# One scaling for two layer norms, and constants made beside the query products, at the entry of a cross attention

### Which function is being tuned?

```python
def _layernorm(x, axis=-1, eps=1e-05):
    m = jnp.mean(x, axis=axis, keepdims=True)
    v = jnp.var(x, axis=axis, keepdims=True)
    return (x - m) / jnp.sqrt(v + eps)

def _L1_xattn_ref(x, latents, mask, ln_x_g, ln_x_b, ln_l_g, ln_l_b, Wq, Wkv, Wout, ln_o_g, ln_o_b):
    def layernorm(t, g, b):
        mu = jnp.mean(t, axis=-1, keepdims=True)
        var = jnp.var(t, axis=-1, keepdims=True)
        return (t - mu) * jax.lax.rsqrt(var + EPS) * g + b
    ...
    xn = layernorm(x, ln_x_g, ln_x_b)          # context, 4 x 2048 x 512
    ln = layernorm(latents, ln_l_g, ln_l_b)    # latents, 4 x 128 x 512
    q = ln @ Wq                                # 512 x 1024, 16 heads of 64
    kv = jnp.concatenate((xn, ln), axis=1) @ Wkv
    ...

x = x + _L1_xattn_ref(ctx_1024, _layernorm(x, axis=-1), mask_BxS2_bk0, ...)
```

### Which lines change?

The constants' block and the two normalisations become one normalisation with a single scaling. Since the output of a first normalisation has mean 0 and variance v / (v + eps), both together scale by 1 / sqrt(v (1 + eps) + eps^2); `twice` selects that constant. The small loads and the load of the query weight `wq` are issued in that block, with the gain and bias of the latents first, then `wq`, then what the constants need. The constants and the low part of the latents are made on VectorE in the block of the query products, ahead of the low parts of the queries.

```diff
--- before.py
+++ after.py
@@ -77,7 +77,7 @@
     nc.all_engine_barrier()
 
 
-def layer_norm(nc, g, name, src, z, zT=None, affine=None, loads=(), clear=None):
+def layer_norm(nc, g, name, src, z, zT=None, affine=None, ready=None, twice=False, loads=(), clear=None):
 
 
     with ExitStack() as ctx:
@@ -105,7 +105,12 @@
                     dve.wait_ge(stats_done, b + 1)
                     nc.vector.bn_aggr(mv[:, b, :], stats[:, b, :]).then_inc(moments_done, 1)
                 dve.wait_ge(moments_done, B)
-                nc.vector.tensor_scalar(veps[:], mv[:, :, 1], EPS, None, ALU.add).then_inc(var_done, 1)
+                if twice:
+
+                    nc.vector.tensor_scalar(veps[:], mv[:, :, 1], 1.0 + EPS, EPS * EPS, ALU.mult, ALU.add)\
+                        .then_inc(var_done, 1)
+                else:
+                    nc.vector.tensor_scalar(veps[:], mv[:, :, 1], EPS, None, ALU.add).then_inc(var_done, 1)
                 dve.wait_ge(std_done, 1)
                 nc.vector.reciprocal(rstd[:], std[:]).then_inc(rstd_done, 1)
                 dve.wait_ge(rstd_done, 1)
@@ -113,6 +118,8 @@
                     nc.vector.tensor_scalar(z[:, b, :], src[:, b, :], mv[:, b, 0:1], rstd[:, b:b + 1],
                                             ALU.subtract, ALU.mult).then_inc(z_done, 1)
                 if zT is not None:
+                    if ready is not None:
+                        dve.wait_ge(*ready)
                     for k in (2, 3):
                         dve.wait_ge(turned, k + 1)
                         if affine is None:
@@ -127,6 +134,8 @@
                 act.wait_ge(var_done, 1)
                 nc.scalar.activation(std[:], veps[:], ACT.Sqrt).then_inc(std_done, 1)
                 if zT is not None:
+                    if ready is not None:
+                        act.wait_ge(*ready)
                     for k in (0, 1):
                         act.wait_ge(turned, k + 1)
                         if affine is None:
@@ -1144,35 +1153,15 @@
         with ExitStack() as sub:
             s = Memory(nc, sub, "a1q")
             lT, wq, wq_in = s.sb("lT", [P, KT, D]), s.sb("wq", [P, KT, H * DH]), s.sem("wq_in")
-            with ExitStack() as sub2:
-                s2 = Memory(nc, sub2, "a1n")
-                z1, z2 = s2.sb("z1", [P, B, D]), s2.sb("z2", [P, B, D])
-                gl, bl = s2.sb("gl", [P, KT]), s2.sb("bl", [P, KT])
-                cols, mask8 = s2.sb("cols", [P, 2, KT]), s2.sb("mask8", [P, NCH * NT], U8)
-                loaded, made = s2.sem("loaded"), s2.sem("made")
-                with nc.Block() as block:
-                    @block.sync
-                    def _(sp):
-                        sp.dma_start(gl[:], d["L1x_gl"]).then_inc(loaded, 16)
-                        sp.dma_start(bl[:], d["L1x_bl"]).then_inc(loaded, 16)
-                        sp.dma_start(cols[:, 0, :], d["L1x_gx"]).then_inc(loaded, 16)
-                        sp.dma_start(cols[:, 1, :], d["L1x_bx"]).then_inc(loaded, 16)
-                        sp.dma_start(mask8[:], d["maskcol"]).then_inc(loaded, 16)
-                        sp.wait_ge(loaded, 80)
-
-                    @block.vector
-                    def _(dve):
-                        nc.vector.memset(negones[:], -1.0).then_inc(made, 1)
-                        nc.vector.tensor_tensor(ident2[:], g.identb[:, 0:DH], g.identb[:, DH:P], ALU.add)\
-                            .then_inc(made, 1)
-                        dve.wait_ge(loaded, 80)
-
-                        nc.vector.tensor_scalar(gx[:], cols[:, 0, :], X_SCALE, None, ALU.mult).then_inc(made, 1)
-                        nc.vector.tensor_scalar(bx[:], cols[:, 1, :], X_SCALE, None, ALU.mult).then_inc(made, 1)
-
-                        nc.vector.tensor_scalar(maskc[:], mask8[:], -MASKED, MASKED, ALU.mult, ALU.add).then_inc(made, 1)
-                layer_norm(nc, g, "a1l1", g.x, z1, loads=[(wq[:].rearrange("p k n -> p (k n)"), d["L1x_wq"], wq_in)])
-                layer_norm(nc, g, "a1l2", z1, z2, lT, affine=(gl, bl))
+            z, gl, bl = s.sb("z", [P, B, D]), s.sb("gl", [P, KT]), s.sb("bl", [P, KT])
+            cols, mask8 = s.sb("cols", [P, 2, KT]), s.sb("mask8", [P, NCH * NT], U8)
+            affine_in, cols_in, made = s.sem("affine_in"), s.sem("cols_in"), s.sem("made")
+
+            layer_norm(nc, g, "a1in", g.x, z, lT, affine=(gl, bl), ready=(affine_in, 32), twice=True,
+                       loads=[(gl[:], d["L1x_gl"], affine_in), (bl[:], d["L1x_bl"], affine_in),
+                              (wq[:].rearrange("p k n -> p (k n)"), d["L1x_wq"], wq_in),
+                              (cols[:, 0, :], d["L1x_gx"], cols_in), (cols[:, 1, :], d["L1x_bx"], cols_in),
+                              (mask8[:], d["maskcol"], cols_in)])
 
             qf = s.sb("qf", [P, FT, D])
             product, q_done = s.sem("product"), s.sem("q_done")
@@ -1204,15 +1193,23 @@
 
                 @block.vector
                 def _(dve):
-                    for f in range(FT):
-                        dve.wait_ge(hi_done, f + 1)
-                        nc.vector.tensor_tensor(q_lo[:, :, f, :], qf[:, f, :].rearrange("p (b n) -> p b n", b=B),
-                                                q_hi[:, :, f, :], ALU.subtract).then_inc(lo_done, 1)
+                    nc.vector.memset(negones[:], -1.0).then_inc(made, 1)
+                    nc.vector.tensor_tensor(ident2[:], g.identb[:, 0:DH], g.identb[:, DH:P], ALU.add).then_inc(made, 1)
+                    dve.wait_ge(cols_in, 48)
+
+                    nc.vector.tensor_scalar(gx[:], cols[:, 0, :], X_SCALE, None, ALU.mult).then_inc(made, 1)
+                    nc.vector.tensor_scalar(bx[:], cols[:, 1, :], X_SCALE, None, ALU.mult).then_inc(made, 1)
+
+                    nc.vector.tensor_scalar(maskc[:], mask8[:], -MASKED, MASKED, ALU.mult, ALU.add).then_inc(made, 1)
                     dve.wait_ge(x_hi_done, 1)
                     nc.vector.scalar_tensor_tensor(out=x_lo[0][:].rearrange("p k n -> p (k n)"),
                                                    in0=lT[:].rearrange("p k n -> p (k n)"), scalar=X_SCALE,
                                                    in1=x_hi[0][:].rearrange("p k n -> p (k n)"), op0=ALU.mult,
                                                    op1=ALU.subtract).then_inc(x_lo_done, 1)
+                    for f in range(FT):
+                        dve.wait_ge(hi_done, f + 1)
+                        nc.vector.tensor_tensor(q_lo[:, :, f, :], qf[:, f, :].rearrange("p (b n) -> p b n", b=B),
+                                                q_hi[:, :, f, :], ALU.subtract).then_inc(lo_done, 1)
 
         def mm_keys(out, e, f):
```

### What did one profiled run look like?

One profiled execution on the slowest core, in us unless ns is written; L12 is line 12 of the kernel. 1 busy time (PEld: TensorE's weight loads), 2 busy tenths in 40 slices (PEclk: granted clock), 3 DMA queues, 4 the chain that ended last, 5 costly groups with the idle time before them and its releaser, 6 DMA issues. The chain is left out here.

```text
span 2215.9 us, 44115 instructions
## 1 busy us (share of the span) xinstructions
PE 1968.0 (89%) x17800; PEld 1085.6 (49%) x17800; DVE 1617.4 (73%) x2826; ACT 1004.3 (45%) x1420; POOL 664.5 (30%) x690
## 2 busy tenths in 40 slices
PE   6799999999688375899999999999999999667898
PEld 3355555555345222455555555555555555433643
DVE  4689999999565774587777777777777776635676
ACT  2699899989310332233333333333333333200453
POOL 3344445444210450133333233333333332213000
PEclk9899999999699578999999999999999999988899
DMA  4332333232031301000000000000000000120300
GB/s 144 96 79 73 89 96 81 69 92 58 29 117 55 148 0 38 27 16 22 22 21 22 22 22 22 22 22 22 22 22 22 3 21 2 49 72 0 118 40 19
DMA packets 40138, 106.16 MB, mean 48 GB/s; under 512 B 19328, under 2 KB 21632, under 8 KB 33792
## 3 DMA queue, kind: packets, MB, share of 16 engines
q1 hardware_dynamic: 39936, 103.35, 15.2%
HBM read 75.42 MB, written 1.05 MB: 35 GB/s over the span
## 5 line engine op out<-in xcount | busy, mean ns | idle before, releaser
L1360 POOL TENSOR_SCALAR a1c_p_hi<-a1c_pf 128x512 f16<-128x512 f32 x272 | 201.3, 740 | 666.1 <-ACT a1c_pf L1416 623.7
L365 POOL TENSOR_SCALAR a0c_p_hi<-a0c_r 128x1024 f16<-128x1024 f32 x128 | 154.6, 1208 | 269.0 <-DVE a0c_r L465 266.1
L1385 ACT ACTIVATE a1c_k_hi<-PS 128x512 f16<-128x512 f32 x136 | 81.2, 597 | 326.9 <-PE PS L1222 326.9
L470 DVE TENSOR_TENSOR a0c_p_lo<-a0c_r,a0c_p_hi 128x1024 f16<-128x1024 f32 x128 | 201.3, 1573 | 0.9 <-POOL a0c_p_hi L365 0.9
L1565 DVE TENSOR_TENSOR a1c_p_lo<-a1c_pf,a1c_p_hi 128x512 f16<-128x512 f32 x272 | 197.9, 729 | 4.9 <-POOL a1c_p_hi L1360 4.9
L1392 ACT ACTIVATE a1c_v_hi<-PS 128x512 f16<-128x512 f32 x136 | 81.5, 599 | 259.0 <-PE PS L1232 206.2
L1416 ACT ACTIVATE a1c_pf<-PS,a_maskc 128x512 f32<-128x512 f32 x256 | 174.9, 685 | 48.6 <-PE PS L1727 39.1
L1508 DVE CUSTOM_DVE_ANT_0 a1c_junk<-PS,a1c_maskr 128x512 bf16<-128x512 f32 x256 | 175.9, 687 | 18.4
L465 DVE TENSOR_TENSOR a0c_r<-PS,a0c_r 128x1024 f32<-128x1024 f32 x128 | 155.3, 1213 | 34.2 <-ACT a0c_r L411 34.1
L1483 DVE SCALAR_TENSOR_TENSOR a1c_k_lo<-PS,a1c_k_hi 128x512 f16<-128x512 f32 x136 | 93.8, 690 | 106.8 <-ACT a1c_k_hi L1385 106.8
L1490 DVE SCALAR_TENSOR_TENSOR a1c_v_lo<-PS,a1c_v_hi 128x512 f16<-128x512 f32 x136 | 94.0, 691 | 86.9 <-ACT a1c_v_hi L1392 86.7
(11 more groups left out here) (359 smaller groups left out, 4773.0 us busy)
## 6 DMA issues: line engine op xcount, KB each, us to landing
a_cf<-in_ctxT SPq DMA_DIRECT2D x16, 1024.0 KB, 5.2
a0c_ks<-a0c_k_hi SPq DMA_DIRECT2D x128, 128.0 KB, 2.4
a1c_cf<-in_ctx SPq DMA_DIRECT2D x16, 1024.0 KB, 4.9
a0c_ks<-a0c_k_lo SPq DMA_DIRECT2D x64, 128.0 KB, 2.3
f_w<-in_w SPq DMA_DIRECT2D x4, 1024.0 KB, 8.7
f_w<-in_w SPq DMA_DIRECT2D x1, 4096.0 KB, 19.9
s1q_w<-in_L1a_wT SPq DMA_DIRECT2D x3, 1024.0 KB, 7.7
w_gate_raw<-in_w_gate SPq DMA_DIRECT2D x1, 2816.0 KB, 9.5
```

Source lines behind the costliest of these rows:

```text
L365: nc.gpsimd.tensor_scalar(p_hi[:, u % 4, :], r[:, u % 4, :], 1.0, 0.0, ALU.mult, ALU.add)\
L470: nc.vector.tensor_tensor(p_lo[:, u % 4, :], r[:, u % 4, :], p_hi[:, u % 4, :], ALU.subtract)\
L1360: nc.gpsimd.tensor_scalar(p_hi[:, v % 4, :], pf[:, v % 2, :], 1.0, 0.0, ALU.mult, ALU.add)\
```

### What were the times without the change?

| what | value |
|---|---|
| median of three runs | 2219.57 us |
| the profiled execution's own time | 2217.67 us |
| its span in the profile | 2215.9 us |
| TensorE matmul busy over the span | 1968.0 us, 89% |
| VectorE busy over the span | 1617.4 us, 73% |
| ScalarE busy over the span | 1004.3 us, 45% |
| 828 to 860 us: TensorE / VectorE / ScalarE / GpSimd busy | 8.20 / 19.68 / 3.63 / 7.63 us of 32 |
| 860 to 877 us: the same | 17.00 / 3.46 / 5.92 / 0.00 us of 17 |

### Faster or slower?

New time over old: 0.9941, so faster.

The changed kernel took 2204.4 us (median of five runs, 2200.69 to 2209.15) against 2218.69 us for the kernel before in the same comparison: a ratio of 0.9941, 95% interval 0.9922 to 0.9961. A later comparison gave 2206.33 us against 2216.53 us, ratio 0.9953 (0.9939 to 0.9968). The ratios rest on all runs of a comparison and so differ a little from the quotients of the two medians, 0.9936 and 0.9954. The forecast was 2207.6 us, range 2203.5 to 2211.5.

The account below looks back on a forecast made before the run. The prediction took the kernel there to be bound by a chain running through one engine at a time. Removing 4.03 + 5.68 + 2.28 = 12.0 us from 2219.57 us gave 2207.6 us, range 2203.5 to 2211.5.

Parts of the forecast that it names:

- The constants' block: Attention entry, block making the constants: without it the normalisation's statistics start 4.03 us sooner.
- The second normalisation: Attention entry, before the query products: with one scaling, what followed the second scaling follows the first, 5.68 us less.
- The latents' low part: End of the query products' block: 2.28 us of VectorE moves into its wait for the first query product.
- query products of unchanged length: TensorE in the attention's entry: query products start at 846.1 instead of 855.80 us, shifting together with what follows.
- the extreme way to a slower kernel: Query products: TensorE's clock stays low throughout, their 27.70 us double, the time is 2235 us; chance of slower 0.02.
- The weight's load: Query weight, issued about 837.4, lands at 845.7, some 0.4 us before needed; if slower, up to a microsecond lost.
- The rest shifts together: After the block: first context chunk's load, its statistics and the products shift together and give nothing back.
- The sum of 12.0: Whole entry chain: the three removed pieces, 4.03 + 5.68 + 2.28 us, add up to 12.0 us gained.

### Why was the prediction right, and which of its steps missed?

**The main cause.** The kernel became about 10 us faster, since the entry of this attention, from its first small load to the first context load of the loop, is a chain in which one engine waits for the other, and it got shorter by 10.15 us (51.40 us before, 41.25 us after; 41.28 us in a second trace). Less waiting and less work in that chain is the cause, since each piece that was put back alone brought its own length back (4.1, 5.7 and 2.2 us). The whole kernel's ratios in two comparisons, 0.9941 and 0.9953, are 13 and 10 us of 2217.

**The constants' block.** The prediction took 4.03 us for the block that loads the small vectors and makes the constants; counted from the entry's first instruction, the statistics of the normalisation start 4.09 us sooner. With the block put back alone they started 4.19 us after that instruction, and the rest of the chain up to the query products kept its 9.47 us.

**The second normalisation.** Predicted 5.68 us; the stretch from the statistics to the query products fell from 15.07 to 9.47 us, 5.60 us. With the second normalisation put back alone it was 15.14 us, so nothing had hidden the second one.

**The latents' low part.** This is one VectorE operation of 2.28 us that stood at the end of the query products' block and now stands at its start. Predicted 2.28 us; from the products' end to the loop's first load 2.22 us went. With the low part put back behind the queries' low parts the same stretch had 4.47 us in place of 2.27. In its new place it runs while VectorE waits for the first query product: it ended at 845.6, and VectorE had nothing to do until 848.0.

**The step that missed: query products of unchanged length.** The prediction shifted TensorE's query products whole, 27.70 us long, and named the clock only as the extreme way to a slower kernel, with the lower level held through all of them. What happened lay between. The products took 29.46 us, since their first 3.55 us ran at a granted clock of 0.50 (1.2 GHz): 1.76 us of the 12.0 forecast were given back. With TensorE kept busy during the statistics by 16 transposes whose result nobody reads, the clock rose before the real transposes and the products took 27.73 us; that run shows the cause. It was no accident of one execution: three traces with the shortened chain (the changed kernel twice, and once with only the latents' low part put back) had 29.44 to 29.48 us, while those with the constants' block or the second normalisation put back had 27.70. The two undone pieces are therefore worth less alone than they took: 2.4 us (43.64 against 41.25) and 3.9 us (45.18 against 41.25), since each also brings the full clock back to the products.

**The weight's load.** The prediction let the load of the query weight land 0.4 us before it was needed. It was issued at 832.58 and took 8.2 us, so it was there at 840.8; TensorE first took from it at 841.22. That step was right to the tenth, and the load is now almost level with the chain: with the 16 added transposes, and so the real ones at full clock, the products waited for it and began 0.86 us after GpSimd, which needs no weight, had started in the same block.

**The rest shifts together.** The prediction let everything behind the entry move with it and give nothing back. The loop over the context took 1032.5 us before and 1032.0 in both traces of the changed kernel. Its length is not that steady, though: in the four variants it lay between 1029.9 (with the added transposes) and 1034.3 us (with the constants' block put back), and no run says why. So this step is borne out to about 2 us, and what each piece is worth is read from the entry and not from the kernel's time.

**Why the time is nevertheless near the forecast.** The sum of 12.0 was 1.8 us too large, and it was taken from 2219.57 us, the median of three runs; 28 later runs of the kernel before have a median of 2216.67 us, 2.9 us lower. The two errors work against each other, and that they nearly cancel is luck: 2216.67 - 10.15 = 2206.5, against 2207.6 forecast and 2204.4 and 2206.33 measured. In the first pair of traces the change seems to bring 12.9 us, but 4.86 us of that lie ahead of the entry, in unchanged code, and were gone in the changed kernel's second trace, while the stages behind the loop gave 2.6 us back; from the second trace the difference is 11.1 us. A part of such spread is the clock's: the 512-wide products of the feed-forward ahead of the entry, the same instructions in both kernels, reached full clock 5.6 us after they began in the trace of before and 3.7 us in that of the changed kernel. (There the record of the first product is missing; its start is taken 1.45 us after the last transposes ahead of it, as in the trace of before.) At half rate that is 0.9 us, what the 4.86 us have beyond the 3.93 us that were there when the feed-forward's second weight was issued; where those come from is open.

### What carries over to other kernels?

When every engine meets at the ends of blocks, read the gaps between the first instructions of consecutive steps; here they priced the removal of each step to a tenth of a microsecond, far below the spread of the whole kernel's time. Then ask what the pause did for the engine behind it: a step brought forward can start before TensorE's clock has risen, and gives back part of what was won. Check last which load was comfortably early and is now level with the chain.

### What did the runs show of the hardware?

**When the clock rose.** In the entry TensorE is idle after the last product of the feed-forward, then runs the 16 transposes, and after a pause of 1.7 to 1.9 us the query products. The rise of its clock from 0.50 to 1.00 did not follow the first transpose by a constant time. These are the six traces without the 16 added transposes, with the moment worked out from the granted clock in slices of 1 us:

| kernel | TensorE idle before the transposes | rise after the first transpose | rise after the feed-forward's last product |
|---|---|---|---|
| before | 22.13 us | 3.6 us | 25.7 us |
| second normalisation put back | 18.47 us | 3.4 us | 21.9 us |
| constants' block put back | 17.20 us | 4.4 us | 21.6 us |
| changed, two traces | 12.8 us | 9.0 us | 21.8 us |
| latents' low part put back | 12.86 us | 8.9 us | 21.8 us |

Against the kernel with the second normalisation, the changed one has the transposes 5.7 us earlier, and the rise stayed where it had been, counted from the feed-forward's end. What TensorE did just before it: in the first two rows 3.4 to 3.6 us of transposes, in the third all 3.7 us of them and 0.7 us of the pause, in the last two the transposes, a pause of 1.75 us and 3.5 us of products. Why the same 16 transposes were enough in the one place and not in the other is not settled by these runs. Only that work placed earlier moves the rise is shown: with the added transposes, which began 8.33 us after the feed-forward's end, it came 12.0 us after that end. The Trainium skill, "TensorE: Matmul & The Clock Gate", Part 1, says that the lower clock is the default and that activity releases it, and that the moment varies from run to run. The run with the added transposes agrees with the first. Of the second, the feed-forward's products are an instance (2.8 to 5.6 us after they began, over the seven traces), while at the entry two traces of the changed kernel agree within 0.1 us.

**Transposes and the full clock.** The 16 transposes took 3.68 us at a granted clock of 0.50 and 2.02 us at 1.00, and with the 16 added ones the clock rose when TensorE had done nothing but transposes for 3.7 us. The Trainium skill, "TensorE: Matmul & The Clock Gate", Part 4, says that the full clock does not engage for TensorE's transpose mode. For these float32 transposes the measurement decides, and it says that it does; the profile calls them MATMUL and does not show whether they ran in that mode.

**VectorE beside GpSimd.** The addition of two 128x64 bfloat16 halves, one of the constants, took 0.13 us while GpSimd was idle and 1.80 us in the changed kernel, where it started 0.14 us after a 1.90 us GpSimd operation on the latents; the two ended within 0.1 us of each other. It cost the chain nothing here: the next long VectorE operation waited for the same GpSimd result, and VectorE was idle for 2.4 us behind that one. The Trainium skill, "GPSIMD Engine Reference", section 1, lists the interfaces to SBUF as shared, with contention for VectorE instructions that have two SBUF inputs; this instruction has two, and the trace agrees: 1.80 us against 0.13 us.
